# Attention, then a mixture of experts: tokens placed in two rounds, and the shared experts' work split ahead of and behind the routed tiles

### What does this kernel compute?

```python
h = _layernorm(x) * (1 + ca) + sa
x = x + ga * attention(h)                  # 32 heads of 8, keys i-8 .. i+7
h = _layernorm(x) * (1 + cb) + sb
scores = sigmoid(h @ gate_w.T)
topv, topi = top_k(scores, 2);  topv = topv / topv.sum(-1)
y = mlp(h, sw1, sw2, sw3)                  # shared expert, every token
for e in range(16):                        # routed experts
    y = y + mlp(h, w1[e], w2[e], w3[e]) * weight_of_e
x = x + gb * y                             # mlp: (silu(h w1) * (h w3)) w2
```

### What does the change do?

NS becomes 47, the largest number of tiles that 4096 pairs on 16 experts can need. The 16 token tiles are placed in two rounds, `ROUND = (0, 10, 16)`. Round 0 is routed by VectorE inside attention iterations 6 and 7: `chances(0)`, `pick(0, 0)`, `pick(1, 0)` and `chosen(0)` in iteration 6, `ranked(0)`, `new_tiles(0)` and `placed(0)` in iteration 7; TensorE's matmuls for it (`count(0)`) stand in iteration 7 between two steps of attention. GpSimd issues the first four of round 0's 20 scatters in iteration 7 and the others behind it; the 12 of round 1 follow. Round 1's rows go on in an expert's last tile where one is open. `modulated` of the last sample runs on VectorE. The zeros are written in six DMAs. Of the shared expert two groups (AHEAD) are computed ahead of the routed tiles and two behind them, where they stand between the steps that combine the results; `finish` waits for the sample's `base` as well, and VectorE's first `times_b` behind the tiles for the last scatter to `yrows`.

```diff
-NS = T * TOPK // P + E
+NS = (T * TOPK + E * (P - 1)) // P
...
-EARLY = TT - U
+ROUND = (0, TT - 3 * U, TT)
+ROUNDS = len(ROUND) - 1
+MOST = max(z - a for a, z in zip(ROUND, ROUND[1:]))
+ZEROED = 6
+AHEAD = 2
...
-ranks = bank[2][:, 0:(TT + 1) * E]
+ranks = M0[:, C * P:C * P + (MOST + 1) * E]
...
         if s == 0:
             sp.wait_ge(row_w, 16 * TOPK * TT)
         if s == 0:
-            sp.wait_ge(sy_p, TT)
+            sp.wait_ge(su_m, SK * AHEAD)
         wait(sp, rT_p, s - RING + 1)
         sp.dma_start(rows[:, s % RING, :], hslots[P * s:P * s + P]).then_inc(fetch[s % RING], 16)
...
+    def place_rows(r, i):
+        if i == 0:
+            gp.wait_ge(pos_s, r + 1)
+        k, t = divmod(i, ROUND[r + 1] - ROUND[r])
+        t += ROUND[r]
+        gp.indirect_dma_start(hslots, bass.IndirectOffsetOnAxis(ap=posi[:, 0, k * TT + t:k * TT + t + 1], axis=0),
+                              hx[:, t, :], None).then_inc(row_w, 16)
...
             load_shared()
         elif it < 3:
             load_second(it - 1)
+        if after == 0:
+            gp.wait_ge(row_z, 16 * ZEROED)
+            for i in range(FIRST):
+                place_rows(0, i)
         rstd2(it)
+    FIRST = 4
     rstd1(0)
     rstd1(1)
     over(main)
-    modulated(B - 1)
-    def place_rows(k, t):
-        gp.indirect_dma_start(hslots, bass.IndirectOffsetOnAxis(ap=posi[:, 0, k * TT + t:k * TT + t + 1], axis=0),
-                              hx[:, t, :], None).then_inc(row_w, 16)
-    gp.wait_ge(row_z, 16 * B)
-    for k in range(TOPK):
-        gp.wait_ge(pos_s, k + 1)
-        for t in range(TT):
-            place_rows(k, t)
+    for i in range(FIRST, TOPK * ROUND[1]):
+        place_rows(0, i)
+    for i in range(TOPK * (ROUND[2] - ROUND[1])):
+        place_rows(1, i)
...
             gate_exp(it - 1)
         if it == 0:
             act.wait_ge(pads, 7)
-        slots = slice(it * (NS // B), (it + 1) * (NS // B))
-        act.dma_start(hslots_t[:, slots], zeros[:, :].unsqueeze(1).to_broadcast([P, NS // B, D])).then_inc(row_z, 16)
+        if it < ZEROED:
+            a, z = it * NS // ZEROED, (it + 1) * NS // ZEROED
+            act.dma_start(hslots_t[:, a:z], zeros[:, :].unsqueeze(1).to_broadcast([P, z - a, D])).then_inc(row_z, 16)
         if it == 1:
             act.wait_ge(mod_p, 3)
...
     silu_g(0)
+    turned_h(B - 1)
     silu_g(1)
-    turned_h(B - 1)
     gate_exp(B - 1)
     silu_g(2)
     act.wait_ge(z_p, TT)
     act.wait_ge(ld_ew, 16)
-    for n in range(3, SK * GROUPS):
+    for n in range(3, SK * AHEAD):
         silu_g(n)
-        if n < 7:
-            widen(0, STAGE, n - 3, 4)
-        if n == 7:
-            act.wait_ge(w_s, 4)
-            act.dma_start(staged[:, 0:REST], w13T[:, STAGE:]).then_inc(ld_ew, 16)
+        widen(0, STAGE, n - 3, 3)
+    act.wait_ge(w_s, 3)
+    act.dma_start(staged[:, 0:REST], w13T[:, STAGE:]).then_inc(ld_ew, 16)
     act.wait_ge(ld_ew, 32)
     for k in range(4):
         widen(STAGE, REST, k, 4)
...
+    def scaled_y(b):
         act.wait_ge(ld_y[b], 16 * TOPK)
+        if b == 0:
+            act.wait_ge(gate_s, 1)
         for u in range(U):
             last = act.activation(yk[:, 0, U * b + u], yk[:, 0, U * b + u], ACT.Copy,
                                   scale=gatew[:, 0, U * b + u:U * b + u + 1])
         last.then_inc(f_a, 1)
+    for n in range(SK * AHEAD, SK * GROUPS):
+        silu_g(n)
+        if n >= SK * AHEAD + 2:
+            scaled_y(n - SK * AHEAD - 2)
+    for b in range(SK * (GROUPS - AHEAD) - 2, B):
+        scaled_y(b)
...
+    def ranked(r):
+        a, z = ROUND[r], ROUND[r + 1]
+        n = z - a
+        dve.wait_ge(rank_p, r + 1)
+        link(dve.tensor_tensor(score[:, a:z], ranks[:, 0:n * E].rearrange("p (t e) -> p t e", e=E),
+                               have[:, :].unsqueeze(1).to_broadcast([P, n, E]), ALU.add))
+        dve.tensor_tensor(have[:, :], have[:, :], ranks[:, n * E:(n + 1) * E], ALU.add).then_inc(rank_s, 1)
+        dve.wait_ge(rank_s, r + 1)
+    new, shift, diff, keep, last_shift = (apart[:, q] for q in range(5))
+    def new_tiles(r):
+        link(dve.tensor_scalar(cnti[:, :], have[:, :], float(P - 1), None, ALU.add))
+        link(dve.tensor_scalar(cnti[:, :], cnti[:, :], P.bit_length() - 1, None, ALU.arith_shift_right))
+        link(dve.tensor_copy(tiles_of[:, r + 1], cnti[:, :]))
+        link(dve.tensor_tensor(new, tiles_of[:, r + 1], tiles_of[:, r], ALU.subtract))
+        link(dve.tensor_tensor_scan(behind[:, r + 1], one, new, behind[:, r, E - 1:E], ALU.mult, ALU.add))
+        link(dve.tensor_tensor(shift, behind[:, r + 1], tiles_of[:, r + 1], ALU.subtract))
+        link(dve.tensor_tensor(diff, last_shift, shift, ALU.subtract))
+    def placed(r):
+        a, z = ROUND[r], ROUND[r + 1]
+        n = [P, z - a, E]
+        rank, near = score[:, a:z], cand[:, 0:z - a]
+        link(dve.scalar_tensor_tensor(near, rank, 1.0 / P,
+                                      tiles_of[:, r].unsqueeze(1).to_broadcast(n), ALU.mult, ALU.is_lt))
+        link(dve.tensor_tensor(near, near, diff.unsqueeze(1).to_broadcast(n), ALU.mult))
+        link(dve.tensor_tensor(near, near, shift.unsqueeze(1).to_broadcast(n), ALU.add))
+        link(dve.scalar_tensor_tensor(near, near, float(P), rank, ALU.mult, ALU.add))
+        link(dve.tensor_tensor(oh[:, :, a:z], oh[:, :, a:z],
+                               near.unsqueeze(1).to_broadcast([P, TOPK, z - a, E]), ALU.mult))
+        pos_r = pos[:, :].rearrange("p (k t) -> p k t", k=TOPK)[:, :, a:z]
+        link(dve.tensor_reduce(pos_r, oh[:, :, a:z], AX.X, ALU.add))
+        dve.tensor_copy(posi[:, 0].rearrange("p (k t) -> p k t", k=TOPK)[:, :, a:z], pos_r).then_inc(pos_s, 1)
+        link(dve.scalar_tensor_tensor(keep, new, 0.0, diff, ALU.is_gt, ALU.mult))
+        link(dve.tensor_tensor(last_shift, last_shift, keep, ALU.subtract))
     def main(it, first, after):
+        if after == 0:
+            ranked(0)
         less_maximum(it, 0)
         by_window(it, 1)
         if not first:
         less_maximum(it, 1)
         if after > 1:
             ln1_stats(it + 2)
+        elif after == 1:
+            chances(0)
+            pick(0, 0)
+        else:
+            new_tiles(0)
         over_sum(it, 0)
         if after > 1:
             ln1_apply(it + 2)
+        elif after == 1:
+            pick(1, 0)
+            chosen(0)
+        else:
+            placed(0)
         residual(it, 0)
         over_sum(it, 1)
         if after:
...
+    def modulated(b):
+        dve.wait_ge(l2_xn, b + 1)
+        dve.wait_ge(mod_ld, 16 * (b + 1))
+        dve.tensor_tensor(h2[:, :, :], h2[:, :, :],
+                          modb[:, b % 2, 2 * D:3 * D].unsqueeze(1).to_broadcast([P, U, D]), ALU.mult).then_inc(l2_mu, 1)
+        dve.wait_ge(l2_mu, b + 1)
+        dve.tensor_tensor(hx[:, U * b:U * b + U, :], h2[:, :, :],
+                          modb[:, b % 2, D:2 * D].unsqueeze(1).to_broadcast([P, U, D]), ALU.add).then_inc(l2_h, 1)
...
+    def owners(r):
         link(dve.tensor_tensor(owner[:, :, :], tileno.unsqueeze(2).to_broadcast([P, NS, E]),
-                               cnt[:, 1].unsqueeze(1).to_broadcast([P, NS, E]), ALU.is_ge))
-        link(dve.tensor_reduce(slot[:, 0], owner[:, :, :], AX.X, ALU.add))
-        dve.tensor_scalar(expert[:, 1:NS + 1], slot[:, 0], float(E - 1), None, ALU.min).then_inc(exp_s, 1)
+                               behind[:, r + 1].unsqueeze(1).to_broadcast([P, NS, E]), ALU.is_ge))
+        link(dve.tensor_reduce(slot[:, 2 + r], owner[:, :, :], AX.X, ALU.add))
+    def owned():
+        link(dve.tensor_tensor(slot[:, 2], slot[:, 2], slot[:, 3], ALU.add))
+        link(dve.tensor_copy(expert[:, 1:NS + 1], slot[:, 2]))
+        dve.tensor_scalar(expert[:, 1:NS + 1], expert[:, 1:NS + 1], E - 1, None, ALU.bitwise_and).then_inc(exp_s, 1)
...
     def finish(b):
         dve.wait_ge(f_c, b + 1)
+        dve.wait_ge(sh_s, U * b + U)
         v = xs[:, U * b:U * b + U, :]
         dve.tensor_tensor(v, v, yk[:, 0, U * b:U * b + U, :], ALU.add).then_inc(f_d, 1)
...
+    for k in range(RING):
+        dve.wait_ge(put[k], 16 * len(range(k, NS, RING)))
+    times_b(6)
+    times_b(7)
+    times_b(8)
...
         wait(pe, xT_s, b)
         wait(pe, lg_s, b)
+        wait(pe, rank_s, b - B + 3 if b < B - 1 else 0)
...
+    def count(r):
+        pe.wait_ge(ohb_s, r + 1)
+        pe.wait_ge(k_s, B)
+        a, z = ROUND[r], ROUND[r + 1]
+        n = z - a
+        pe.matmul(ranks[:, 0:n * E], before, ohb[:, a:z, :].rearrange("p t e -> p (t e)"),
+                  start=True, stop=False, skip_group_check=True)
+        for t in range(n):
+            last = pe.matmul(ranks[:, (t + 1) * E:(n + 1) * E].rearrange("p (t e) -> p t e", e=E), onesb,
+                             ohb[:, a + t, :].unsqueeze(1).to_broadcast([P, n - t, E]), start=False,
+                             stop=t == n - 1, skip_group_check=True)
+        last.then_inc(rank_p, 1)
     def main(it, first, after):
```

(23 more changed lines are left out.)

191 lines of the change are left out of this document (88 added, 103 removed).

### What does the profiler show before the change?

The page is one execution under the profiler, slowest core; times in us unless marked ns, Lnnn a source line. Parts: engine busy times, 40 slices in busy tenths (PEclk is TensorE's granted clock), DMA queues, the critical chain, the costliest instruction groups (busy, mean ns, idle before and its releaser), DMA issues.

```text
span 485.4 us, 11925 instructions
## 1 busy us (share of the span) xinstructions
PE 404.3 (83%) x4946; PEld 294.3 (61%) x4946; DVE 237.6 (49%) x471; ACT 122.5 (25%) x265; POOL 139.7 (29%) x138
## 2 busy tenths in 40 slices
PE   2779897998999998978859987879999999999000
PEld 0548686887878786857324645456777777776000
DVE  1265674567676757466544656442222222221093
ACT  1102121221213131302106300403333333433240
POOL 7100030121202020202200678601433343334362
PEclk9998999799999999999879999879999999999655
DMA  8033918765242424170100244222232223320582
GB/s 292 12 78 82 261 42 211 228 156 173 77 135 76 135 70 119 59 217 3 65 2 0 76 143 150 86 65 67 79 99 89 91 89 94 103 91 10 145 294 81
DMA packets 53420, 52.72 MB, mean 109 GB/s; under 512 B 22245, under 2 KB 48398, under 8 KB 52759
## 3 DMA queue, kind: packets, MB, share of 16 engines
q1 hardware_dynamic: 41120, 28.94, 21.2%
q0 software_dynamic: 4576, 12.40, 8.3%
q10 hardware_dynamic: 7670, 10.62, 6.5%
HBM read 28.88 MB, written 21.05 MB: 103 GB/s over the span
## 4 chain that ended last, share of the span: by engine, by line
PE 77%; DVE 10%; issue 5%; DMA 3%; ACT 1%; another core or an unknown queue 1%; POOL 1%; SPq 0%; POOLq 0%; DVEq 0%; ACTq 0%
PE bank L1226 13%; PE bank L1241 8%; PE bank L1142 7%; PE bank L1058 7%; PE bank L993 7%; PE bank L1031 6%; PE bank L1152 4%; PE bank L1040 3%; PE bank L1046 3%; PE bank L1075 3%; PE bank L1010 2%; PE bank L1210 2%; PE bank L1234 2%; DVE region L951 2%; PE bank L1023 2%
## 5 line engine op out<-in xcount | busy, mean ns | idle before, releaser
L468 POOL DMA_INDIRECT yrows<-second_region,sloti x48 | 47.3, 985 | 91.5 <-ACT second_region L613 90.7
L1226 PE MATMUL bank<-region,second_region 128*128 x192 | 68.0, 479 | 0.5 <-DVE second_region L925 0.3
L925 DVE COPY second_region<-bank 128x256 f32<-128x256 f32 x48 | 20.4, 425 | 88.1 <-PE bank L1210 88.1
L1241 PE MATMUL bank<-w,second_region 88*128 x192 | 49.6, 380 | 1.1 <-ACT second_region L608 1.1
L454 POOL DMA_INDIRECT hslots<-hx,posi x32 | 35.8, 1118 | 38.4 <-DVE posi L832 29.0
L1142 PE MATMUL bank<-xT_region,sw 128*128 128x512 f32 (+1 forms) x96 | 46.0, 634 | 0.6 <-DVE second_region L722 0.6
L1031 PE MATMUL bank<-region,second_region 64*32 64x128 f32 x1024 | 37.6, 278 | 8.8 <-issue 8.8
L1226 PEld LDWEIGHTS bank<-region,second_region 128*128 128x128 f32 x192 | 33.8, 196 | 14.3 <-issue 4.5
L424 POOL TENSOR_TENSOR rstd2s<-ve,cft 128x2 f32<-128x2 f32 x8 | 5.6, 701 | 119.8 <-DVE ve L736 119.8
L713 DVE RECIPROCAL second_region<-bank 128x256 f32<-128x256 f32 x16 | 28.1, 1758 | 23.6 <-PE bank L1063 23.6
L1031 PEld LDWEIGHTS bank<-region,second_region 64*32 64x32 f32 x1024 | 27.0, 108 | 18.8 <-issue 18.7
(11 more groups left out here) (142 smaller groups left out, 602.4 us busy)
## 6 DMA issues: line engine op xcount, KB each, us to landing
hslots<-zeros ACTq DMA_DIRECT2D x8, 768.0 KB, 4.7
second_region<-hslots SPq DMA_DIRECT2D x48, 128.0 KB
region<-vd SPq DMA_DIRECT2D x32, 128.0 KB, 3.1
region<-yrows SPq DMA_DIRECT2D x16, 256.0 KB, 5.9
modb<-moddram SPq DMA_DIRECT2D x8, 384.0 KB, 4.0
w<-w2T POOLq DMA_DIRECT2D x4, 704.0 KB, 7.0
xs<-x SPq DMA_DIRECT2D x8, 256.0 KB, 4.4
region<-second_region SPq DMA_DIRECT2D x64, 32.0 KB, 1.9
```

The costliest lines, as they stand in the source:

```text
L468: gp.indirect_dma_start(yrows, bass.IndirectOffsetOnAxis(ap=sloti[:, s:s + 1], axis=0), yo[:, s % RING, :], None, bounds_check=TOPK * T - ...
L925: dve.tensor_copy(rT[:, s % 2].rearrange("p c t -> p (c t)"), RTP).then_inc(rT_s, 1)
L1226: last = pe.matmul(UP(s), rT[:, s % 2, c, :], w13[:, c, bass.ds(experts[s], 1), :], start=c == 0, stop=c == C - 1)
L1241: last = pe.matmul(YP(s), hT2[0:IH, s % 2, k, :], w2[:, k, bass.ds(experts[s], 1), :], start=k == 0, stop=k == 1)
```

### How long did it take before?

| | |
|---|---|
| median of 3 runs | 484.52 us (481.84 to 484.7) |
| the profiled execution | 487.2 us, span 485.4 us |
| TensorE's mean granted clock | 0.934 of full speed |
| TensorE busy | 404.3 us (83%) |
| VectorE busy | 237.6 us (49%) |
| GpSimd busy | 139.7 us (29%) |
| ScalarE busy | 122.5 us (25%) |
| the chain that ended last | TensorE 77%, VectorE 10%, issue 5%, DMA 3% |

### What was expected?

TensorE was taken to bound attention and tiles, with scatters and routing between and mostly VectorE behind. 3.4 - 38.8 - 2.5 + 14.1 = -23.8 us gave a 461.6 us span, 460.9 on the median, stated as 462; range 456 to 467.

### Did it help?

The kernel now needs 4.9% less time.

| | before | after |
|---|---|---|
| median | 484.61 us (481.84 to 485.19, 4 runs) | 461.27 us (458.84 to 469.08, 4 runs) |
| span of the profiled execution | 485.4 us | 459.4 us |
| TensorE's mean granted clock | 0.934 | 0.952 |
| TensorE busy | 404.3 us (83%) | 404.0 us (88%) |
| VectorE busy | 237.6 us (49%) | 243.3 us (53%) |

The changed kernel is faster: a ratio of 0.9514, 95% interval [0.9467, 0.956], at 461.27 us where 462 was forecast. A second set of six runs of the same changed kernel, taken with the last experiments, had 456.61 us, 0.9422 [0.9373, 0.9471]. The 469.08 us were taken in a slower state of the chip; the ratios leave such runs out, the medians don't.

What follows compares the result with a forecast made beforehand.

Steps and rivals of the forecast that it cites:

- Attention: Iterations 6 and 7, with round 0's routing inserted: +3.4 us, bounds 1.9 and 10.9.
- Iteration 6: Attention: new VectorE instructions make the reciprocal 1.7 us late and hold TensorE 1.5 us.
- Iteration 7: Attention: `ranked(0)` and `new_tiles(0)` on VectorE delay TensorE by 0.6 + 1.5 - 0.2 = 1.9 us.
- Between: From the shared expert's first product after attention to the first turn of rows: 49.1 against 87.9 us, -38.8.
- The scatters' margin: Ahead of the tiles: 28 scatters at 1.41 us, then landing and fetch, done at 283.7, 2.3 us early.
- rival (1): Ahead of the tiles: the scatters are last; at 1.75 us each tiles begin 7 us later, 469; chance 0.14.
- Tiles: Routed tiles: one of 48 less, at 2.54 us, -2.5 us; the slow start stays.
- The tail: Behind the tiles, to VectorE's last finish: +14.1 us, bounds +10 and +31.
- Z + 22.3: Z is the last matmul of the tiles, forecast at 412.7; 22.3 us later the last silu and product end.
- The lower bound of this step: Behind the tiles: +10 us, if VectorE gets three pairs of products further under the matmuls.
- The rest, 6.6 us, stays: From VectorE's last finish to the end of the span: 6.6 us, unchanged.
- rival (5): Bigger gain: no wait for the second choice of experts, and attention holds only 1.9 us: 456; chance 0.08.

Runs made afterwards that it cites:

- The two halves: Kernel before with only the shared expert's split (48 tiles): 492.25 us, 1.0172; changed kernel with all four shared groups ahead of the tiles: 478.37 us, 0.9886.

### Why was the prediction right?

The forecast of 462 met 461.27, and its own span of 461.6 met 459.4. The second set, 456.61, lies 5 us lower, at the lower end of the forecast's range of 456 to 467. The mechanism is the forecast's: the scatters leave the path, the one-hot matrices hold the first turn, and the split fills the tail. Some of the nearness is luck, as the steps show.

**Attention, right in its sum and wrong in its parts.** Iteration 6: 1.7 us late was forecast and 1.65 measured for the reciprocal, 1.5 and 1.4 for TensorE. But the forecast let these 1.5 stand, and TensorE had made up all but 0.2 by 210.36. Iteration 7's instructions cost what was forecast (1.9): `ranked` 0.56 and the longer wait 1.28. The remaining 1.3 is clock, which the forecast did not have: the projection behind that wait took 1.91 us instead of 1.03 and the four matmuls that turn rows behind it 1.06 instead of 0.60, with a granted clock of 0.76 from 225 to 230 us. So 1.3 too much and 1.3 too little make 3.4. In the second trace the same stretch, counted from the projection ahead of iteration 6, costs 4.4 instead of 3.4; there the last projection was slow as well.

**Between, 1.1 us too hopeful.** The steps stood at: second round's rows known 258.9 forecast, 258.8 measured; gates and the third product done 267.2 and 268.1; one-hot matrices done 283.9 and 285.1; `sitters` 2.0 and 2.69; first turn 286 and 287.61. The term that was mis-sized is TensorE's: three `up_shared` took 12.24 us where 10.46 from the earlier trace rows fitted the other times, and the `down_shared` behind them pace VectorE's base adds. That was clock, not a wait of TensorE: the granted clock was 0.67 from 255 to 260 us, and in the changed kernel's second trace, with 1.00 there, the same matmuls took 10.55, and from the start of `count(1)` to that of `sitters` it took 29.5 us instead of 31.2. (That trace lost it elsewhere: its first two `up_shared` took 10.17 us instead of 8.80, and the whole stretch is 49.9.) The forecast's own sum is also too short here: the steps that it names behind 267.2 add up to 17.4 us, which is 284.6 and not 283.9.

**The scatters' margin, and the rule against the change.** 1.41 us a scatter was forecast, 1.36 measured over the 28 (38.2 us), so they were ready ahead of `sitters`, with 5.8 us to spare instead of 2.3. The prediction took one slow scatter of 2.02 us from the trace of before; that trace has three more that took 1.50, 1.90 and 2.79, and all of these began within one-hot instructions of VectorE. Now one took 2.92 us. The Trainium skill's rule (SBUF — State Buffer, Who interferes with whom) agrees with these: the scatters that took over 1.3 us all began within a VectorE instruction with two SBUF inputs and were held for about what was left of it. What it costs is set by where a scatter begins, and 28 of the 32 took less than 1.3 us, so rival (1) did not happen. Taking away the four early scatters did make it happen: 5.06 us of wait.

**Tiles, 1.4 us better.** One tile less is 2.5. Most of the rest is clock at the start: in the ten microseconds after the first turn the old trace had 0.66 and 26 matmul records, the new one 0.78 and 32, and the first tile's last product began 9.4 us behind the first turn before and 8.3 now.

**The tail, 1.0 us worse, with two terms wrong that nearly cancel.** The 20.0 us of VectorE's work after Z + 22.3 had five pairs at 1.82 (9.1 us) and eight `base` at 0.87 (7.0). Measured, the pairs took 0.88, 1.88, 0.87, 0.88 and 0.87, 5.4 us, since GpSimd's product now runs beside a base add and not beside the next pair; the base adds had a mean of 0.73 instead of 0.42, and eight `base` took 9.2 us. The six `up_shared` took 22.35 us instead of 20.9 (the granted clock was 0.67 from 412 to 417 us; in the second trace, with 1.00, they took 20.76), and VectorE waited 1.6 us for `down_shared`. The lower bound of this step does not come out either: three pairs fewer at 1.82 are +8.6, not +10. That VectorE's work sets the tail was the forecast's view, and it holds for the order as it was, 18.24 of 21 us busy. But this was no bound: another order of the same work took 36.4 us where this one took 43.3 and 40.5.

**"The rest, 6.6 us, stays" was wrong.** It became 3.8. The stretch was not the store's: it was GpSimd's closing step, 7.1 us after its last product. Before, that product ended 0.7 us ahead of the last finish; now it ends 3.5 us ahead. This 2.8 and the tiles' 1.4 outweigh what was too hopeful in between and behind (1.1 and 1.0), and the span comes out some 2 us below the forecast's 461.6: the errors of the parts, 6 us in all, partly cancel, which is luck.

None of the rivals came: no first turn behind a DMA, the full clock from 298 to 408, and no tail that hides nothing. The second set's time is that of rival (5), but not by its cause, since the wait ahead of `sitters` is 7.10 us there too. The two halves measured alone show how unlike a sum of edits the change is: -9.2 and +7.4 us in span, against -26.0 for both.

### What carries over to other kernels?

Give an edit its price for the state in which the other edits leave the kernel: splitting the shared work cost 1.7% alone and was worth 17 us once the scatters were early. Where a tail is bound by one engine, look whether that engine idles at the tail's start: the order in which TensorE feeds it was worth 4 to 7 us without removing anything. And look at which engine closes last; ending GpSimd's work some microseconds ahead of the rest can be worth more than balancing the load to the last instruction.

### What did the runs show of the hardware?

- GpSimd's closing step took 7.0 to 7.2 us beyond its last instruction in each of these kernels (8.8 less a product of 1.64, 8.3 less 1.26, 7.13 less a memset of 0.10), and the span ended within 0.3 us of it in all but the kernel where its products were moved.
- An indirect scatter of 128 rows took GpSimd 0.96 us for the most part, and up to 2.92 where it began within a VectorE instruction with two SBUF inputs; where over 0.3 us of that instruction were left, the excess was about as much (0.38 us for 0.49, 1.96 for 2.08).
- Two instructions stretched each other: the base add went from 0.42 to between 0.81 and 1.25 us beside GpSimd's product, and GpSimd's product took 1.65 us instead of 1.26 in several places.
- The same matmuls took longer where the granted clock was lower behind a wait of TensorE: four of a projection 1.03 or 1.91 us (0.76 from 225 to 230), three `up_shared` 10.55 or 12.24 (1.00 and 0.67), eight matmuls of the first up steps 2.53, 3.87 or 4.90. It moved single stages by 1 to 2 us from one execution to the next. The start of `up_shared` differed by up to 6 us (237.39 and 243.44) with attention's code unchanged; the later one has a granted clock of 0.91 from 100 to 140 us, where the other has 0.96, but that this is all of it was not shown.
